# Gate matmuls on four column strips, and work of the opening stage moved later

**Trace summary.** One profiled execution on the slowest core, in us unless ns is written; L12 is line 12 of the kernel. 1 busy time (PEld: TensorE's weight loads), 2 busy tenths in 40 slices (PEclk: granted clock), 3 DMA queues, 4 the chain that ended last, 5 costly groups with the idle time before them and its releaser, 6 DMA issues.

```text
span 193.1 us, 4131 instructions
## 1 busy us (share of the span) xinstructions
PE 169.5 (88%) x1479; PEld 126.4 (65%) x1479; DVE 145.5 (75%) x379; ACT 101.4 (53%) x243; POOL 84.7 (44%) x115
## 2 busy tenths in 40 slices
PE   0549999995989999999999987699999978699993
PEld 0446666672657768677677964689999857366572
DVE  5499999997568689999999699959796841346543
ACT  8525369523856554576656768548787742500000
POOL 5276696954040558498887997203050000000000
PEclk9999999999999999999999999579999999999999
DMA  4997799100001100000000000000000000012233
GB/s 126 291 351 207 67 218 197 27 5 10 3 3 27 36 10 5 6 3 9 0 3 0 0 5 2 0 0 3 0 0 0 2 0 3 3 54 77 91 109 109
DMA packets 14197, 9.96 MB, mean 52 GB/s; under 512 B 5576, under 2 KB 14160, under 8 KB 14176
## 3 DMA queue, kind: packets, MB, share of 16 engines
q1 hardware_dynamic: 14144, 9.68, 20.0%
q10 hardware_dynamic: 32, 0.01, 0.0%
HBM read 7.39 MB, written 2.10 MB: 49 GB/s over the span
## 4 chain that ended last, share of the span: by engine, by line
PE 54%; DVE 25%; ACT 6%; SPq 5%; issue 3%; DMA 3%; POOL 2%; ACTq 0%; DVEq 0%
PE PS L1009 8%; PE PS L916 6%; PE PS L870 5%; PE PS L783 4%; PE PS L745 4%; PE PS L997 4%; PE PS L844 4%; DVE Q L1061 3%; PE PS L827 3%; PE PS L747 3%; DVE VM L1038 3%; DMA X<-in_x 2%; DVE ST L1053 2%; SPq L325 2%; PE PS L982 2%
## 5 line engine op out<-in xcount | busy, mean ns | idle before, releaser
L459 POOL TENSOR_TENSOR SM<-SM,neghalf 128x16 f32<-128x16 f32 x8 | 23.5, 2936 | 5.2 <-DVE SM L1207 5.2
L416 POOL TENSOR_TENSOR X<-X,GNB 128x512 f32<-128x512 f32 x8 | 10.2, 1274 | 21.8 <-PE PS L783 21.8
L870 PE MATMUL PS<-MU,QKT 128*128 128x256 f32 x64 | 16.8, 411 | 0.7 <-ACT QKT L596 0.6
L1009 PE MATMUL PS<-QKT,VE 128*128 128x256 f32 x64 | 15.7, 390 | 0.0
L552 ACT ACTIVATE D<-PS 128x512 f32<-128x512 f32 x16 | 9.4, 596 | 11.6 <-PE PS L747 7.9
L707 PE MATMUL PS<-QKT,WZ 128*64 128x256 f32 x64 | 15.3, 385 | 0.0
L870 PEld LDWEIGHTS PS<-MU,QKT 128*128 128x128 f32 x64 | 13.0, 208 | 2.9 <-issue 1.1
L745 PE MATMUL PS<-late,identb 128*128 128x512 bf16 x30 | 11.4, 382 | 3.7 <-ACT C L552 1.6
L507 ACT COPY QKT<-PS 128x512 f32<-128x512 f32 x16 | 8.8, 587 | 11.3 <-PE PS L697 11.3
L1009 PEld LDWEIGHTS PS<-QKT,VE 128*128 128x128 f32 x64 | 11.6, 189 | 4.2 <-issue 2.5
L1362 DVE SCALAR_TENSOR_TENSOR QKT<-PS,RCI,Q 128x256 f32<-128x256 f32 x16 | 7.0, 478 | 9.3 <-PE PS L1009 9.3
(11 more groups left out here) (183 smaller groups left out, 446.1 us busy)
## 6 DMA issues: line engine op xcount, KB each, us to landing
X<-in_x SPq DMA_DIRECT2D x8, 256.0 KB, 4.5
C<-in_ctx SPq DMA_DIRECT2D x16, 128.0 KB, 3.9
W<-in_L_ffn_w SPq DMA_DIRECT2D x4, 512.0 KB, 8.8
out<-QKT SPq DMA_DIRECT2D x7, 256.0 KB, 2.2
MROW<-MHL SPq DMA_DIRECT2D x24, 4.0 KB
MU<-in_L_ffn_mu SPq DMA_DIRECT2D x1, 256.0 KB, 4.2
B2R<-in_L_ffn_b SPq DMA_DIRECT2D x16, 16.0 KB, 1.6
out<-QKT SPq DMA_DIRECT2D x2, 128.0 KB, 1.8
```

Source lines behind the costliest of these rows:

```text
L459: pool.tensor_tensor(SM[:, u, 4], SM[:, u, 3], neghalf[:], ALU.pow).then_inc(gn_rs, 1)
L870: mm = pe.matmul(PS[:, 1, c * ES:(c + 1) * ES], XNT[:, b % 2, k, c * P:(c + 1) * P], MU[:, k], start=(k == 0), stop=(k == DC - 1))
L1009: mm = pe.matmul(PS[:, 4 + b % 2, c * D:(c + 1) * D], ECT[:, b, k, c * P:(c + 1) * P], SO[:, b % 2, k], start=(k == 0), stop=(k == EC - 1))
```

**Starting point.**

- time, median of 3 executions: 194.17 us (194.08 to 195.07)
- profiled execution: its own time, and its span: 194.86 us, 193.1 us
- PE busy: 169.5 us, 88%
- DVE busy: 145.5 us, 75%
- ACT busy: 101.4 us, 53%
- POOL busy: 84.7 us, 44%

**Reference program.**

```python
def _L0_xattn_ref(q, k, v, Wi_w, Wi_b, Wf_w, Wf_b, gn_w, gn_b):   # q = layernorm(x), k = v = ctx
    gate_in = jnp.concatenate([q, k, v], axis=-1)
    itilde = jnp.einsum('bsd,hd->bhs', gate_in, Wi_w) + Wi_b[None, :, None]
    ftilde = jnp.einsum('bsd,hd->bhs', gate_in, Wf_w) + Wf_b[None, :, None]
    csum = jnp.cumsum(jax.nn.log_sigmoid(ftilde), axis=-1)
    Fmat = csum[..., :, None] - csum[..., None, :]
    Dtilde = jnp.where(tril(seq), Fmat, -jnp.inf) + itilde[..., None, :]
    max_d = jnp.max(Dtilde, axis=-1, keepdims=True)
    D = jnp.exp(Dtilde - max_d)
    Ctilde = jnp.einsum('bhid,bhjd->bhij', qh, kh) * D / TAU
    maxit = jnp.maximum(jnp.abs(jnp.sum(Ctilde, axis=-1, keepdims=True)), jnp.exp(-max_d))
    Htilde = jnp.einsum('bhij,bhjd->bhid', Ctilde, vh) / (maxit + 1e-06)
    xn = (x - mean) / jnp.sqrt(var + 1e-05)          # per head, x = Htilde
    return xn.reshape(bs * seq, DIM) * gn_w + gn_b

def _L0_ffn_ref(x, ln_gamma, ln_beta, mu, scale, w1, b1, w2, b2):
    xn = _layernorm(x, ln_gamma, ln_beta)
    x_unit, mu_unit = _l2norm(xn, axis=-1), _l2norm(mu, axis=0)
    logits = jnp.einsum('bnd,des->bnes', x_unit * scale, mu_unit)
    dispatch = jax.nn.softmax(logits, axis=1)
    combine = jax.nn.softmax(logits.reshape(B, N, E * S), axis=-1).reshape(B, N, E, S)
    slot_in = jnp.einsum('bnd,bnes->besd', xn, dispatch)
    h = jax.nn.gelu(jnp.einsum('besd,edh->besh', slot_in, w1) + b1[None, :, None, :], approximate=False)
    slot_out = jnp.einsum('besh,ehd->besd', h, w2) + b2[None, :, None, :]
    return jnp.einsum('besd,bnes->bnd', slot_out, combine)
```

**Change tried.**

- The gate matmul of a batch is written as eight matmuls with 32 weight columns each, which go to four strips of 32 columns of TensorE, in place of four with 64. Two strips then hold a partial sum, which ScalarE copies out (`gate_sum`) and VectorE adds in `gate_rows_a`.
- The head means leave the opening loop of VectorE: two come after the rows of the first four batches have been split, the others inside attention batches 0 to 3. Their step with the last column is one fused operation. `centre` on GpSimd moves with them.
- The norms of the matrix MU are taken as columns (8 matmuls with one column, a power on GpSimd, two matmuls that spread the factors) in place of a sum over all partitions, a square root and a reciprocal.
- QKT transposes use four PSUM banks in place of two. `stats` and `norm` are interleaved in another order; `gate_rows_a(0)` comes before `norm(5)`, and `gates(7)` behind `args_direct(0)`.
- MU is loaded behind all x and context, and the biases in two DMAs. W1 is loaded when the attention loop has ended; until then its tile holds the decay factors that had shared memory with the context.
- Two filler matmuls (`warm`) in the first two turns of the attention loop go.

```diff
-               CX[1][:].rearrange("p b d -> p (b d)").rearrange("p (c h i) -> p c h i", c=NC, h=H)]
+               W1[:].rearrange("p k e j -> p (k e j)").rearrange("p (c h i) -> p c h i", c=NC, h=H)]
...
+        QKB = [0, 1, 5, 3]
+        GTB = [2, 7]
...
             load(1)
+            load(2)
+            for g, v in ((0, Wi_b), (1, Wf_b)):
+                sp.dma_start(BW[H * g:H * g + H, 0:1], v.unsqueeze(1)).then_inc(bias_in, 16)
+            for b in range(3, NB):
+                load(b)
             sp.dma_start(MU[:], mu.rearrange("(k p) e s -> p k (e s)", p=P)).then_inc(mu_in, 16)
-            for b in range(2, NB):
-                load(b)
...
-            for k in range(DC):
-                sp.dma_start(W1[:, k], w1[:, k * P:(k + 1) * P, :].rearrange("e p h -> p e h")).then_inc(moe_in, 16)
...
+            sp.wait_ge(hd_ps, NT)
+            for k in range(DC):
+                sp.dma_start(W1[:, k], w1[:, k * P:(k + 1) * P, :].rearrange("e p h -> p e h")).then_inc(moe_in, 16)
...  GpSimd
                 pool.tensor_tensor(RS[:, t:t + NC], LV[:, t:t + NC], neghalf[:, 0:NC], ALU.pow).then_inc(ln_rs, 1)
-                if b == 0:
-                    pool.wait_ge(mu_in, 16)
-                    pool.tensor_tensor(MUQ, MU[:], MU[:], ALU.mult).then_inc(musq, 1)
-                if b == 5:
-                    masks()
-                if b >= 1:
-                    centre(b - 1)
-            centre(NB - 1)
+                if b == 4:
+                    late_mask()
+            pool.wait_ge(mu_in, 16)
+            pool.tensor_tensor(MUQ, MU[:], MU[:], ALU.mult).then_inc(musq, 1)
+            head_mask()
+            pool.wait_ge(mu_max, 1)
+            pool.tensor_tensor(MUR[:], MUR[:], neghalf[:, 0:EC], ALU.pow).then_inc(mu_rs, 1)
             recon_matrix()
+            centre(0)
...
             ev(0)
+            centre(1)
             ev(1)
...
             for b in range(NB):
+                if b == 0:
+                    centre(2)
+                    centre(3)
+                    centre(4)
+                if b in (1, 2, 3):
+                    centre(b + 4)
                 pool.wait_ge(s_ps, NC * b + NC)
                 residual(b)
...  ScalarE
+            def gate_sum(g):
+                act.wait_ge(gate_ps, GB * (g + 1))
+                if g == 1:
+                    act.wait_ge(row_step, 8)
+                act.copy(GA, PS[2 * GH:4 * GH, GTB[g], 0:SEQ]).then_inc(ga_sb, 1)
...
-            act.wait_ge(mu_max, 1)
-            act.activation(MUN[:], MUN[:], ACT.Sqrt).then_inc(mu_sqrt, 1)
...
-                if v == 2 and half == 0:
-                    act.wait_ge(ve_sb, NT)
...
-            decay(0, 0)
             act.wait_ge(rows_one, 1)
             act.wait_ge(split, 2 * NS)
             for k in range(2):
                 act.dma_start(GROW[NS:KR, 0, k, :], GHL[HPC * k:HPC * k + HPC, 0]).then_inc(rows_in[0], 16)
+            gate_sum(1)
+            decay(0, 0)
...  TensorE
-                for k in range(4):
-                    mm = pe.matmul(PS[0:2 * GH, 2 + g, 0:SEQ], WZ[:, k, w:w + 2 * GH],
-                                   QKT[:, NC * b:NC * b + NC, k, :], start=(b % GB == 0 and k == 0),
-                                   stop=(b % GB == GB - 1 and k == 3))
+                for k in range(2):
+                    for j in range(4):
+                        kk, i = 2 * (j // 2) + k, GH * (j % 2)
+                        mm = pe.matmul(PS[GH * j:GH * j + GH, GTB[g], 0:SEQ], WZ[:, kk, w + i:w + i + GH],
+                                       QKT[:, NC * b:NC * b + NC, kk, :], start=(b % GB == 0 and k == 0),
+                                       stop=(b % GB == GB - 1 and k == 1))
                 mm.then_inc(gate_ps, 1)
+            def mu_norms():
+                pe.wait_ge(bg_sb, 1)
+                pe.wait_ge(musq, 1)
+                for e in range(EC):
+                    for k in range(DC):
+                        mm = pe.matmul(PS[:, 6, e:e + 1], MUQ[:, k, e * P:(e + 1) * P], ones[:, 0:1],
+                                       start=(k == 0), stop=(k == DC - 1))
+                mm.then_inc(mu_sum, 1)
+            def mu_factors():
+                pe.wait_ge(mu_rs, 1)
+                for e in range(EC):
+                    mm = pe.matmul(PS[:, 5, ES + e * P:ES + (e + 1) * P], MUR[:, e:e + 1].to_broadcast([P, P]), ident[:],
+                                   start=True, stop=True)
+                mm.then_inc(mu_bc, 1)
...
             for t in range(4):
                 qk_transposes(t)
+            gates(0)
+            qk_transposes(4)
+            qk_transposes(5)
+            gates(1)
+            gate_biases()
+            qk_transposes(6)
+            qk_transposes(7)
+            gates(2)
+            qk_transposes(8)
+            gates(3)
...
+            gates(5)
+            mu_norms()
+            qk_transposes(14)
+            qk_transposes(15)
+            gates(6)
...
             args_direct(0)
+            gates(NB - 1)
             rows_transposes(0)
+            mu_factors()
             args_direct(1)
             scores(0)
...
-                if v < 2:
-                    pe.wait_ge(dec_sb, 4)
-                    warm(1, 5)
...  VectorE
                 for c in range(NC):
-                    dve.tensor_scalar(VL[:, NC * b + c], CX[c][:, b].rearrange("p (h v) -> p h v", h=H)[:, :, HD - 1],
-                                      HD ** 0.5, None, ALU.mult).then_inc(v_last, 1)
-                dve.tensor_tensor(vm, vm, vl, ALU.subtract).then_inc(v_dif, 1)
+                    dve.scalar_tensor_tensor(out=VM[:, NC * b + c],
+                                             in0=CX[c][:, b].rearrange("p (h v) -> p h v", h=H)[:, :, HD - 1],
+                                             scalar=-HD ** 0.5, in1=VM[:, NC * b + c], op0=ALU.mult,
+                                             op1=ALU.add).then_inc(v_dif, 1)
...
-                dve.tensor_scalar(GT[:], PS[0:2 * GH, 2 + g, 0:SEQ], BG[:, 0:1], None, ALU.add).then_inc(st, 1)
+                dve.scalar_tensor_tensor(out=GT[:], in0=PS[0:2 * GH, GTB[g], 0:SEQ], scalar=BG[:, 0:1], in1=GA,
+                                         op0=ALU.add, op1=ALU.add).then_inc(st, 1)
...
             stats(0)
+            norm(0)
             stats(1)
-            for b in range(NB):
+            weights()
+            stats(2)
+            norm(1)
+            for b in range(2, 5):
+                stats(b + 1)
                 norm(b)
-                if b == 0:
-                    weights()
-                if b + 2 < NB:
-                    stats(b + 2)
-                head_means(b)
...
+            stats(6)
+            dve.wait_ge(bg_ps, 1)
+            dve.tensor_copy(BG[:], PS[0:2 * GH, 6, EC:EC + 1]).then_inc(bg_sb, 1)
+            stats(7)
+            gate_rows_a(0)
+            for b in range(5, NB):
+                norm(b)
             dve.wait_ge(gn_zero, 2)
             gate_rows_b(0)
             gate_rows_c(0)
+            floor_mu()
             split_rows(0)
+            head_means(0)
+            head_means(1)
             token_cols(0)
             gate_rows_a(1)
-            inverse_mu()
+            unit_mu()
...  the attention loop of VectorE
                 if b == 0:
                     kv(0)
                     qf(0)
+                    head_means(2)
...
                 if b + 1 < NB:
                     kv(b + 1)
                     qf(b + 1)
+                if b == 0:
+                    head_means(3)
+                    head_means(4)
+                if b in (1, 2, 3):
+                    head_means(b + 4)
```

More of the change, by code:

```diff
@@ L65, in xattn_ffn @@
         D0 = sb("D0", [P, NC * H * P])
+        W1 = sb("W1", [P, DC, E, HID])
         DEC = [D0[:].rearrange("p (c h i) -> p c h i", c=NC, h=H),
-               CX[1][:].rearrange("p b d -> p (b d)").rearrange("p (c h i) -> p c h i", c=NC, h=H)]
-        SIN = [v.rearrange("p c h i -> p (c h i)").rearrange("p (e b s) -> p e b s", e=E, b=NB) for v in DEC]
+               W1[:].rearrange("p k e j -> p (k e j)").rearrange("p (c h i) -> p c h i", c=NC, h=H)]
+        SIN = [v.rearrange("p (e b s) -> p e b s", e=E, b=NB)
+               for v in (D0[:], CX[1][:].rearrange("p b d -> p (b d)"))]
         VE = sb("VE", [P, NT, H, HD])
@@ L113, in xattn_ffn @@
         BG = sb("BG", [2 * GH, 1])
+        BW = sb("BW", [2 * H, 1])
+        SEL = sb("SEL", [2 * H, 2, GB, H])
         WW = sb("WW", [2 * H, 3 * D])
@@ L118, in xattn_ffn @@
         B1 = sb("B1", [P, EP])
-        W1 = sb("W1", [P, DC, E, HID])
         W2 = sb("W2", [P, EP, D])
         MU = sb("MU", [P, DC, ES])
-        MUN = sb("MUN", [P, ES])
+        MUR = sb("MUR", [P, EC])
         ST = sb("ST", [P, NT, 6])
@@ L127, in xattn_ffn @@
         VM = sb("VM", [P, NT, H])
-        VL = sb("VL", [P, NT, H])
         JNK = sb("JNK", [P, D])
@@ L131, in xattn_ffn @@
         FA = JNK[0:2 * GH]
+        GA = JNK[0:2 * GH]
         RES = sb("RES", [GH, 2, SEQ])
```

(126 more changed lines are left out.)

5 lines of the change are left out of this document (removed).

**After the run.** Change in run time: +1.8%.

The changed kernel takes 197.8 us (median of 4 executions, 196.67 to 198.98) against 194.29 us before: the ratio is 1.018 with a 95% interval of 1.012 to 1.025. It is slower by some 3.5 us. The profiled execution took 196.67 us, with a span of 194.9 us; it is the fastest of the four, and only 1.8 us over the profiled one of the kernel before. One execution of all that follow ran in a slower state (193.55 us, in the second experiment), and the ratios leave it out.

A forecast was written before the change was run, and what follows sets the result against it. The prediction took VectorE's chain of waits to bound the opening up to 33.5 us, with TensorE full beside it. 194.2 - 9.7 (opening) + 1.7 (loop) gave 186.2 us, range 181.5 to 190.5.

The forecast's parts named there:

- The opening stage gets shorter by about 9.7 us: Opening up to the attention loop: head means leave VectorE's list (10.2 us), less 1.5, plus 1 us; first rows 9.7 us earlier.
- The gate matmuls on four strips take half the time: Gate matmuls on TensorE in the opening: strips side by side take half of 15.3 us, about 7.5 us less.
- The head means that come back into the loop cost 1.7 us in all: Attention loop: head means for batches 5 to 7, about 1.1 us each, can delay VectorE's product for TensorE; 1.7 us added.
- The sum: Whole kernel: 194.2 us less 9.7 us in the opening plus 1.7 us in the loop gives 186.2 us.
- The way in which it could get slower: Start of attention loop: without fillers TensorE's clock halves for 25 us, adding over 10 us, about 197 us; chance of slower 0.03.
- The late load of W1: W1's load, moved behind the attention loop: claimed to cost nothing.

The follow-up runs named there:

- the second experiment: Changed kernel with VectorE taking the head means of batches 5, 6 and 7 one turn earlier, GpSimd's order untouched; 191.17 us, ratio 0.987 to the kernel before.

**Why the prediction was wrong.**

The main cause of the outcome: in turns 2 and 3 of the attention loop GpSimd waits for head means that VectorE computes last in its turn, and the power of the group norm, which VectorE needs next, is queued on GpSimd behind that wait. VectorE stands still for 4.25 and 4.24 us, TensorE waits five times between 66 and 85 us, for 1.25 to 3.05 us, and the loop loses more than the opening had gained. With the operation on GpSimd that waits (the centring) moved behind the power and nothing else altered, the kernel took 189.2 us in place of 197.8.

Step by step:

- **The opening stage gets shorter by about 9.7 us: right in size, only in part in its working.** It was said that VectorE's list sets the start of the loop, that eight batches of head means, 1.27 us each, leave it, and that waits for ScalarE give 1.5 us back. VectorE does finish the rows of the first four batches at 29.6 us in place of 40.0, and its waits for ScalarE on the way there are 1.85 and 0.39 us. But the scores of the first tile start only 7.1 us earlier (34.43 against 41.53 us): TensorE works without a wait from 21.48 to 38.9 us, so its own list now sets the start. The rest is gained in the first tiles, where the kernel before waited 1.15 us for GROW, among others; the scores of tile 4 start 9.2 us earlier (50.01 against 59.24 us). No run took the opening apart, so what each part of the change gives there is open.
- **The gate matmuls on four strips take half the time: right in kind, a little too high.** 7.5 us were forecast off; the group fell from 15.3 to 9.1 us, 6.2 us off. The Trainium skill, TensorEngine Tiling (Array Packing), section Key Properties, says that different tiles can execute weight loads and matmuls in parallel. The trace agrees: a batch takes 1.07 us with 16 records of 32 columns (the first one 1.62 us), where 8 records of 64 columns took 1.94 us.
- **The head means that come back into the loop cost 1.7 us in all: the step that failed.** It priced the work moved to VectorE and not the order of the work. The diff and the kernel showed that GpSimd's `centre(b + 4)` comes first in its turn and waits for `head_means(b + 4)`, which comes last in VectorE's turn; that `head_rs(b - 2)`, the power, follows `centre` on GpSimd; and that VectorE's `post_b` (NRM) waits for it. From tile 4 to tile 15 the loop took 55.82 us in place of 43.57, so 12.3 us were lost. With the centring last the same stretch took 47.39 us: 8.4 of the 12.3 us belong to the order, with the lower clock that came with it. With no head means for batches 5 to 7 at all the stretch took 45.58 us and the kernel 188.4 us, 1.8 and 0.8 us less, so the work itself comes close to the 1.7 us (that kernel keeps the centring ahead of the power, so this is not an exact price). The last 2.0 us of the stretch had no term either, and their cause is open.
- **The sum.** 194.2 - 9.7 + 1.7 gave 186.2 us. With the loss as measured it is 194.2 - 9.2 + 12.3 = 197.3 us, against 197.8 us measured; behind tile 15 the profiled execution is 1.2 us shorter than before. With the centring last the kernel stays 3.0 us above the forecast.
- **The way in which it could get slower (no filler matmuls, the clock halves at the start of the loop for 25 us, 197 us): wrong, and that its number came out is chance.** The granted clock was 1.00 up to 81 us. With the two filler matmuls back the kernel took 196.7 us. Later the clock did fall, to 0.66 on average from 80 to 90 us: it fell after TensorE had waited 1.85 us for VectorE and 1.51 us for GpSimd, and the next wait, 3.05 us, lies in the slow stretch. The bare wait on GpSimd without any head means brought the same 0.66, and without that wait the clock was 1.00 there: the fall follows from the wait and makes it dearer. The scores of tile 10 took 1.24 us in place of 0.73, and from tile 10 to 11 it took 5.30 us in place of 3.65.
- **The late load of W1: right, it costs nothing.** It moves at 110 to 120 us (107 GB/s there), some 40 us before the experts need it.

These are the rows of the chain of waits of the changed kernel, followed back from 75 us, that a reader should find suspicious (start us, length us, what): the chain leaves the pair of PE and DVE, runs over GpSimd and holds 5.87 us of "issue", time that it puts down to no work at all. GpSimd's timeline says what that time is: its wait of 5.90 us for the head means.

```profile
55.89 5.87 issue
61.79 1.16 POOL VE L359 x2
62.95 1.23 POOL X L427
64.18 2.89 POOL SM L470
```

Two runs show that it is the wait and not the work. With the head means one turn earlier, so that GpSimd has centred before the input of the power is ready, the loop from tile 4 to 15 took 44.50 us, nearly as before. With no head means for batches 5 to 7 but a bare wait on GpSimd in their place, the time rose from 188.4 to 193.8 us, and VectorE waited 4.25 and 4.24 us again. The Trainium skill, Trainium Architecture — The Big Picture, section Inside one NeuronCore, says that each engine has its own instruction stream and that they synchronize only through semaphores. The trace agrees, and it shows the other side of that: within one stream everything behind a wait is late too, here a power whose input had been ready since 59.87 us and which started at 64.14 us.

What stays open: the kernel with the centring last still needs 3.8 us more from tile 4 to 15 than the kernel before. Two pieces are seen, 1.6 us from tile 8 to 9 (5.23 against 3.65 us, VectorE busy 9.76 of 10 us) and 1.3 us from tile 9 to 10 (5.61 against 4.27 us, in part at the lower clock). Without the head means of batches 5 to 7 these two steps took 3.92 and 4.27 us, so both come mostly with the head means, although that kernel keeps the centring ahead of the power. How the rest splits between the head means, the centring and their contention was not tried.

**What to carry to other kernels.**

When work moves into a loop, don't price its duration alone: find on each engine that takes part what stands behind the new wait, and when the engine that ends that wait gets to it. If the result is needed late but its wait stands early, put it behind the work that others need next; here one such move was worth 8.6 us. And an engine that got more work from a change and is busy for less of the time than before points to a wait, not to load: VectorE was busy 5.64 of 10 us in place of 8.12.

**What the runs showed of the hardware.**

Some VectorE operations stretch while GpSimd works. Beside the residual or EK on GpSimd, the running sum of the gate rows took 1.64 us, the cast of GHL 1.35 us, and NRM 1.10 us; in the kernel before, with GpSimd idle, the first two took 0.68 and 0.27 us, and NRM took 0.68 us in the later turns. Others do not: the product with the decay factors took 1.22 us beside the centring (at 61.62 us) and with GpSimd idle (at 68.83 us), and the statistics 0.74 us beside the power (at 85.26 us) and with GpSimd idle (at 70.69 us). VectorE's timeline of the changed kernel, then GpSimd's:

```profile
46.23 1.64 DVE L1139 TENSOR_TENSOR_SCAN RES<-ones,RES 32x256 f32<-32x256 f32 x1
...
54.05 1.35 DVE L1160 CAST GHL<-G 32x256 bf16<-32x256 f32 x1
```

```profile
45.82 1.51 POOL L427 TENSOR_TENSOR X<-X,GNB 128x512 f32<-128x512 f32 x1
47.29 0.99 POOL L464 TENSOR_TENSOR EK<-C,TT 128x256 f32<-128x256 f32 x1
...
53.94 1.32 POOL L427 TENSOR_TENSOR X<-X,GNB 128x512 f32<-128x512 f32 x1
```

The Trainium skill, GPSIMD Engine Reference, section Specifications, has GpSimd's SBUF interfaces shared with VectorE, with contention for instructions of certain kinds; the trace agrees, by the lengths above. So GpSimd work that moves beside a full VectorE can have a price on VectorE as well.

The granted clock of TensorE, 2.4 GHz at 1.00, went down to 1.2 GHz (0.50) for a part of the attention loop in five of the seven kernels, each time around waits of TensorE. In the changed kernel it was 0.50 from 82 to 88 us, after waits of 1.85 and 1.51 us; the wait of 3.05 us began as it fell. With the filler matmuls back, and with the bare wait on GpSimd, the mean from 80 to 90 us was 0.66 as well. With the centring last it was 0.50 from 73 to 76 us, right after one wait of 1.51 us, and with the head means one turn earlier from 48 to 58 us, after 1.75 us and within 2.66 us. In the kernel before and in the one without the head means of batches 5 to 7 it was 1.00 up to 110 us.
